# Two sets of gate and up weight tiles instead of one in the first feed-forward product

### Which function is being tuned?

```python
xq = _ste(x, axis=-1)              # rounded to 255 levels per token
w1q = _ste(w_gate_up, axis=-1)     # the same per output row
gate_up = jnp.einsum('bsh,oh->bso', xq, w1q)
gate, up = (gate_up[..., :I], gate_up[..., I:])
h = jax.nn.silu(gate) * up
hq = _ste(h, axis=-1)
w2q = _ste(w_down, axis=-1)
return jnp.einsum('bsi,oi->bso', hq, w2q)
```

### What does the change do?

The four tiles become pairs. A helper issues the transfers of one block into set `ib % 2`; block 0 is issued ahead of the loop, and block `ib + 1` ahead of the matmuls of block `ib`. The transfers of a block wait for the matmuls and evictions of the block two before, and each set counts on a semaphore of its own (LB, LF).

```diff
+            w1g = [es.enter_context(nc.sbuf_tensor(f"s5_w1g{i}", [128, 16 * 512], BF16, is_transpose_dest=True)) for i in range(2)]
...
+            def emit_w1_batch(ib):
+                wb = ib % 2
+                ww = ([(sPE, pe_blk[ib - 2]), (sDVE, ev_blk[ib - 2])]
+                      if ib >= 2 else [])
                 for hc in range(16):
-                    p.add("sync", lambda e, ib=ib, hc=hc: e.dma_start(
-                        out=w1g[:, hc * 512:(hc + 1) * 512],
+                    p.add("sync", lambda e, ib=ib, hc=hc, wb=wb: e.dma_start(
+                        out=w1g[wb][:, hc * 512:(hc + 1) * 512],
                         in_=w1q_st[ib * 512:(ib + 1) * 512, hc * 128:(hc + 1) * 128],
-                        transpose=True), waits=(ww if hc == 0 else []), inc=LB, inck=16)
...
+                        transpose=True), waits=(ww if hc == 0 else []), inc=LBF[wb], inck=16)
...
+                t_wl[ib] = p.add("sync", lambda e, ib=ib, wb=wb: e.dma_start(
+                    out=sb1u[wb][:], in_=bass.AP(s1d_t, DFF + ib * 512, [[0, 128], [1, 512]])),
+                    inc=LBF[wb], inck=16)
+
+            emit_w1_batch(0)
+            for ib in range(NIB):
+                if ib + 1 < NIB:
+                    emit_w1_batch(ib + 1)
+                wb = ib % 2
                 for tb in range(ONT):
                     gi = unit % 2
-                    mwg = [(LB, t_wl), (LA, t_qxT)]
+                    mwg = [(LBF[wb], t_wl[ib]), (LA, t_qxT)]
...
+                pe_blk[ib] = sPE.n
+                ev_blk[ib] = ev_h[unit - 1][1]
```

More of the change, by code:

```diff
@@ L753, in build_nc @@
             qxT = es.enter_context(nc.sbuf_tensor("s5_qxT", [128, 16 * OS], BF16, is_transpose_dest=True))
[L754 to L757, removed]
+            w1g = [es.enter_context(nc.sbuf_tensor(f"s5_w1g{i}", [128, 16 * 512], BF16, is_transpose_dest=True)) for i in range(2)]
+            w1u = [es.enter_context(nc.sbuf_tensor(f"s5_w1u{i}", [128, 16 * 512], BF16, is_transpose_dest=True)) for i in range(2)]
+            sb1g = [es.enter_context(nc.sbuf_tensor(f"s5_sb1g{i}", [128, 512], F32)) for i in range(2)]
+            sb1u = [es.enter_context(nc.sbuf_tensor(f"s5_sb1u{i}", [128, 512], F32)) for i in range(2)]
             gd = [es.enter_context(nc.sbuf_tensor(f"s5_gd{i}", [128, 512], F32)) for i in range(2)]
@@ L765, in build_nc @@
             THB = [TA, TB]
+            LBF = [LB, LF]
             for hc in range(16):
@@ L776, in build_nc @@
             st_h = {}
-            pe_ib = 0
+            pe_blk = {}
+            ev_blk = {}
+            t_wl = {}
             unit = 0
-            for ib in range(NIB):
-                ww = [(sPE, pe_ib), (sDVE, ev_h[unit - 1][1])] if ib >= 1 else []
+            def emit_w1_batch(ib):
+                wb = ib % 2
+                ww = ([(sPE, pe_blk[ib - 2]), (sDVE, ev_blk[ib - 2])]
+                      if ib >= 2 else [])
                 for hc in range(16):
-                    p.add("sync", lambda e, ib=ib, hc=hc: e.dma_start(
-                        out=w1g[:, hc * 512:(hc + 1) * 512],
+                    p.add("sync", lambda e, ib=ib, hc=hc, wb=wb: e.dma_start(
+                        out=w1g[wb][:, hc * 512:(hc + 1) * 512],
@@ L784, in build_nc @@
                         in_=w1q_st[ib * 512:(ib + 1) * 512, hc * 128:(hc + 1) * 128],
-                        transpose=True), waits=(ww if hc == 0 else []), inc=LB, inck=16)
-                    p.add("sync", lambda e, ib=ib, hc=hc: e.dma_start(
-                        out=w1u[:, hc * 512:(hc + 1) * 512],
+                        transpose=True), waits=(ww if hc == 0 else []), inc=LBF[wb], inck=16)
+                    p.add("sync", lambda e, ib=ib, hc=hc, wb=wb: e.dma_start(
+                        out=w1u[wb][:, hc * 512:(hc + 1) * 512],
@@ L788, in build_nc @@
                         in_=w1q_st[DFF + ib * 512: DFF + (ib + 1) * 512,
                                    hc * 128:(hc + 1) * 128],
[L790 to L796, removed]
+                        transpose=True), inc=LBF[wb], inck=16)
@@ new lines, in emit_w1_batch @@
+                p.add("sync", lambda e, ib=ib, wb=wb: e.dma_start(
+                    out=sb1g[wb][:], in_=bass.AP(s1d_t, ib * 512, [[0, 128], [1, 512]])),
+                    inc=LBF[wb], inck=16)
+                t_wl[ib] = p.add("sync", lambda e, ib=ib, wb=wb: e.dma_start(
+                    out=sb1u[wb][:], in_=bass.AP(s1d_t, DFF + ib * 512, [[0, 128], [1, 512]])),
+                    inc=LBF[wb], inck=16)
+            emit_w1_batch(0)
[3 more added lines that the diff above has]
+                wb = ib % 2
@@ L802, in build_nc @@
                     for hc in range(16):
-                        t_mg = p.add("tensor", lambda e, gi=gi, hc=hc, tb=tb: e.matmul(
+                        t_mg = p.add("tensor", lambda e, gi=gi, hc=hc, tb=tb, wb=wb: e.matmul(
                             pg[gi][:], qxT[:, hc * OS + tb * 128: hc * OS + (tb + 1) * 128],
-                            w1g[:, hc * 512:(hc + 1) * 512],
+                            w1g[wb][:, hc * 512:(hc + 1) * 512],
                             start=(hc == 0), stop=(hc == 15)),
@@ L811, in build_nc @@
                     for hc in range(16):
-                        t_mu = p.add("tensor", lambda e, gi=gi, hc=hc, tb=tb: e.matmul(
+                        t_mu = p.add("tensor", lambda e, gi=gi, hc=hc, tb=tb, wb=wb: e.matmul(
                             pu[gi][:], qxT[:, hc * OS + tb * 128: hc * OS + (tb + 1) * 128],
-                            w1u[:, hc * 512:(hc + 1) * 512],
+                            w1u[wb][:, hc * 512:(hc + 1) * 512],
                             start=(hc == 0), stop=(hc == 15)),
                             waits=(mwu if hc == 0 else []), inc=(sPE if hc == 15 else None))
-                    pe_ib = t_mu
-                    t_gd = p.add("vector", lambda e, gi=gi, tb=tb: e.scalar_tensor_tensor(
+                    t_gd = p.add("vector", lambda e, gi=gi, tb=tb, wb=wb: e.scalar_tensor_tensor(
                         out=gd[gi][:], in0=pg[gi][:], scalar=sx_all[:, tb:tb + 1],
-                        in1=sb1g[:], op0=ALU.mult, op1=ALU.mult),
+                        in1=sb1g[wb][:], op0=ALU.mult, op1=ALU.mult),
                         waits=[(sPE, t_mg)] + ([(sACT, ev_h[unit - 2][2])] if unit >= 2 else []),
@@ L825, in build_nc @@
                         waits=[(sDVE, t_gd)], inc=sACT)
-                    t_ud = p.add("vector", lambda e, gi=gi, tb=tb: e.scalar_tensor_tensor(
+                    t_ud = p.add("vector", lambda e, gi=gi, tb=tb, wb=wb: e.scalar_tensor_tensor(
                         out=ud[gi][:], in0=pu[gi][:], scalar=sx_all[:, tb:tb + 1],
-                        in1=sb1u[:], op0=ALU.mult, op1=ALU.mult),
+                        in1=sb1u[wb][:], op0=ALU.mult, op1=ALU.mult),
                         waits=[(sPE, t_mu)], inc=sDVE)
```

### What does the profiler show before the change?

The page is one execution under the profiler, slowest core; times in us unless marked ns, Lnnn a source line. Parts: engine busy times, 40 slices in busy tenths (PEclk is TensorE's granted clock), DMA queues, the critical chain, the costliest instruction groups (busy, mean ns, idle before and its releaser), DMA issues. The chain is left out here.

```text
span 9231.9 us, 59339 instructions; the slowest of 8 cores (8670.0 to 9231.9 us)
## 1 busy us (share of the span) xinstructions
PE 4348.5 (47%) x18064; PEld 1819.2 (20%) x18432; DVE 2452.5 (27%) x2655; ACT 1946.1 (21%) x2103; POOL 541.5 (6%) x964
## 2 busy tenths in 40 slices
PE   0019999621212212121158747557677670036366
PEld 0004444200000000000022213223233230013133
DVE  7400000032333333234443321112222125501011
ACT  4401111132323222233355510000000003300000
POOL 0101111100000000000000001000000000000000
PEclk9999999855656565555589979788888885568688
DMA  5543222276767666666531122321111112253543
GB/s 197 204 109 107 77 78 75 61 65 66 69 67 70 68 70 67 67 77 127 108 88 42 42 98 78 79 53 35 46 42 39 49 36 107 102 118 99 115 100 88
DMA packets 927118, 758.42 MB, mean 82 GB/s; under 512 B 730080, under 2 KB 829152, under 8 KB 894944
## 3 DMA queue, kind: packets, MB, share of 16 engines
q1 hardware_dynamic: 862176, 530.08, 34.5%
q0 software_dynamic: 64640, 224.51, 6.4%
HBM read 372.53 MB, written 224.45 MB: 65 GB/s over the span
## 5 line engine op out<-in xcount | busy, mean ns | idle before, releaser
L616 PE MATMUL s_ot<-s_pt,s_VT 128*128 128x512 bf16 x1280 | 575.5, 450 | 2094.7 <-DVE s_pt L660 1246.9
L370 PE MATMUL s_ps<-s_xnT,s_wqb 128*128 128x512 bf16 x5018 | 1102.3, 380 | 654.5 <-DVE s_wqb L358 649.1
L951 PE MATMUL s5c_pd<-s5c_w2s,s5c_qhT 128*128 128x512 bf16 x2760 | 622.9, 386 | 971.8 <-DMA s5c_sb<-s2d 968.8
L803 PE MATMUL s_pg<-s_w1g,s_qxT 128*128 128x512 bf16 x2759 | 658.2, 390 | 575.9 <-DMA s_sb1u<-s1d 572.5
L650 ACT ACTIVATE s_pt<-s_ssp 128x1024 bf16<-128x1024 f32 x640 | 646.7, 1017 | 739.0 <-PE s_ssp L646 722.1
L370 PEld LDWEIGHTS s_ps<-s_xnT,s_wqb 128*128 128x128 bf16 x5120 | 501.5, 98 | 1254.8 <-issue 652.4
L455 DVE TENSOR_REDUCE s_am<-s_wt 128x1 f32<-128x2048 f32 (+1 forms) x104 | 297.4, 2860 | 1392.5 <-DMA s_wt<-w 1392.5
L812 PE MATMUL s_pu<-s_w1u,s_qxT 128*128 128x512 bf16 x2760 | 632.4, 379 | 3.0
L528 ACT ACTIVATE s_qn<-s_ti 128x512 bf16<-128x512 int32 (+1 forms) x416 | 304.5, 742 | 1554.7 <-DVE s_ti L519 1553.9
L616 PEld LDWEIGHTS s_ot<-s_pt,s_VT 128*128 128x128 bf16 x1280 | 136.4, 107 | 2508.3 <-issue 2459.5
L624 PE MATMUL s_dn<-s_pt,ones_bb 128*128 128x512 bf16 x1225 | 557.6, 455 | 0.0
(11 more groups left out here) (83 smaller groups left out, 3272.2 us busy)
## 6 DMA issues: line engine op xcount, KB each, us to landing
s_wt<-w SPq DMA_DIRECT2D x88, 1024.0 KB, 18.8
s_x<-x SPq DMA_DIRECT2D x64, 1024.0 KB, 4.9
s_wqf<-wqkv SPq DMA_DIRECT2D x768, 64.0 KB, 2.3
w1q_st<-s_qn POOLq DMA_DIRECT2D x88, 512.0 KB, 14.0
s_wt<-w SPq DMA_DIRECT2D x16, 2816.0 KB, 25.1
kqvT<-s_kq POOLq DMA_DIRECT2D x320, 128.0 KB, 2.2
w2q_st<-s_qn POOLq DMA_DIRECT2D x16, 1408.0 KB, 14.8
h_st<-s_hb POOLq DMA_DIRECT2D x176, 128.0 KB, 2.0
```

What stands on the lines that cost most here:

```text
L370: t_mm = p.add("tensor", lambda e, bank=bank, bi=bi, dc=dc, tb=tb: e.matmul(ps2[bank][:], wqb[bi][:, dc * 128:(dc + 1) * 128], xnT[:, dc * ...
L616: t = p.add("tensor", lambda e, kc=kc, nk=nk, bi=bi, pb=pb, ka=kaddr(kc): e.matmul(pot[pb][:], VT[bi][:, ka:ka + 128], ptall[:, kc * 512:( ...
L803: t_mg = p.add("tensor", lambda e, gi=gi, hc=hc, tb=tb: e.matmul(pg[gi][:], qxT[:, hc * OS + tb * 128: hc * OS + (tb + 1) * 128], w1g[:, h ...
L951: t_md = p.add("tensor", lambda e, di=di, bi=bi, ic=ic, tt=tt: e.matmul(pd5[di][:], qhT[:, ic * 1024 + tt * 128: ic * 1024 + (tt + 1) * 12 ...
```

### How fast was the old version?

| what | value |
|---|---|
| median of 3 runs | 9565.03 us |
| lowest and highest run | 9233.58 and 9617.81 us |
| the profiled execution, its own time | 9233.58 us |
| its span (slowest core, core 2) | 9231.9 us |
| spans of the 8 cores in it | 8670.0 to 9231.9 us |
| PE busy | 4348.5 us, 47% of the span |
| DVE busy | 2452.5 us, 27% |
| ACT busy | 1946.1 us, 21% |
| DMA moved | 758.42 MB, mean 82 GB/s |

### What did the forecast say?

In the touched stage TensorE was taken as the limit while it has weights, otherwise the weight transfers one after the other. 471.8 + 17 = 489 us saved, 9233.6 - 489 = 8745 us, range 8680 to 9090 us.

### Faster or slower?

Faster: a run takes 5.3% less time than it did.

The changed kernel took 8769.6 us (median of 14 runs, 8491.6 to 9178.2) against 9538.9 us for the kernel before (median of 14, 9216.5 to 9729.3). The ratio of the two on record is 0.947, with a 95% interval of 0.9403 to 0.9538: the change makes the kernel faster by 5.3%, which of 9233.6 us is 489 us. The medians lie 769 us apart, because the runs of either kernel fall into groups and the medians stand in different ones: six runs before took 9216.5 to 9270.4 us and seven after 8724.1 to 8778.3 us, some 500 us less, but eight before took 9533.8 us or more.

The account below looks back on a forecast made before the run.

Parts of the forecast that it names:

- 471.8 us of waits: TensorE's ten waits for weights in the touched stage, all but the first block's, 47 us each, predicted to vanish.
- 17 us of slow starts: First 16 matmuls after each of ten waits take 5.2 us, not 3.6 us or less; about 1.7 us each saved.
- the slowest core gains the whole 489 us: All cores do the same work, so the slowest was to gain all 489 us of waits and slow starts.
- The transfers had room: A block's 46 us of weight transfers would hide under 112 us of its matmuls, even at twice their length.
- The way to the other side: Granted clock drops in the unbroken stretch; matmuls take twice their 1230 us, about 9990 us in all; slower given 0.03.

### Why was the prediction right?

**The main cause.** Ten times the kernel let TensorE stand idle for 47 us while the next block's gate and up weights were brought in by 32 transposing transfers. Issued a block ahead, they run beside the 110 us of the block's matmuls and all ten waits are gone: on core 7 the waits fell from 564.6 us in eleven to 102.2 us in one, and the stage from 1709.7 to 1214.6 us. It is the lead that does it. With both tile sets kept but each block's transfers issued only behind the block before, the stage took 1702.5 to 1725.5 us, as before the change. The Trainium skill, "DMA: Bandwidth & Descriptors", section "Rules for kernel authors", gives the same advice (issue early, compute, wait late); these runs agree, with 47 us of wait against none.

**The sum.** I forecast 471.8 us of waits and 17 us of slow starts, 489 us in all, and 8745 us; the measured ratio of 0.947 makes 489 us of the 9233.6 us from which the forecast started, that is 8744 us. On core 7 the stage's saving of 495 us is made of 564.6 - 98.2 = 466 us of waits ahead of blocks 1 to 10 and 495 - 466 = 29 us of faster matmuls.

**What was luck in it.** That forecast and ratio meet at 489 us is partly chance, since the ratio's interval makes it 427 to 551 us. So is the median of 8769.6 us beside 8745: the forecast started from 9233.6 us, the lowest of three runs, while the median before, over 14 runs, was 9538.9 us and fell by 769 us, of which the stage's 495 us explain a part. I also held that the slowest core gains the whole 489 us. In the profiled executions it did not: core 2, the slowest in both, gained 355 us in the stage (1711.7 to 1356.7 us), because its granted clock dipped, and began the stage 455 us earlier (at 5455.5 instead of 5910.5 us), ahead of all that the change touches.

**The slow starts were sized too small.** I put them at 1.7 us each from a single block. Step by step on core 7, the first 16 matmuls of the eleven blocks took 25 us more than eleven usual steps of 3.45 us before the change, 2.3 us each, and 2.7 us more, once, after it. That is 22 us for the ten starts; most of the other 6 us were six steps of 4.20 us in block 0, at a granted clock of 0.82. In a wait the clock stands at 0.50, its 1.2 GHz level, and a block begins there before it gets back to 1.00, 2.4 GHz. The windows of core 7 of the kernel before, in the wait ahead of block 1 and from its first matmul at 5519.58 us on, show it (the last three numbers: granted clock, DMA share, GB/s):

```profile
5510.00:5515.00 5.00, 0.00 (x0) 0.00 (x0) 0.00 (x0) 0.00 (x0) 0.00 (x0) 0.50 0.43 97
...
5520.00:5525.00 5.00, 5.00 (x18) 1.97 (x17) 0.00 (x0) 0.00 (x0) 0.00 (x0) 0.73 0.01 3
5525.00:5530.00 5.00, 5.00 (x25) 2.28 (x24) 2.19 (x3) 0.63 (x1) 0.00 (x0) 1.00 0.01 2
```

**The transfers had room, as argued.** I held that 46 us of transfers would hide under 112 us of matmuls even at twice their length. With every weight issued twice the stage stayed at 1213.4 to 1214.8 us on all eight cores; issued three times, about 130 us, ten waits of 18 us came up on core 7 and it grew to 1412.6 us. With ten of the eleven loads left out it was 1213.6 to 1214.6 us at full clock, so hidden transfers cost nothing that shows. What is left is TensorE itself: 352 steps of 16 matmuls at 3.45 us make 1214 us.

**The way to the other side did not come about.** I named a fall of the clock to its lower level over 1200 us of unbroken matmuls. Six of eight cores held 1.00 through the stage in the profiled execution, and all eight with the weights issued twice. Cores 2 and 3 of the changed kernel were granted 0.89 on average, in stretches of 0.81 between stretches near 1.00, and took 1357 us for the stage, 143 us more. The window of core 2's stage (last three numbers as above):

```profile
5455.00:6813.00 1358.00, 1349.28 (x5505) 583.57 (x5619) 384.09 (x525) 111.44 (x176) 94.39 (x175) 0.89 0.21 52
```

The same two cores ran slowly ahead of it too: core 2's attention output product, which the change does not touch, had a median matmul of 437 ns against 379 ns before. So the dip is not one of this stage alone, and the lowest of core 2's successive windows of 115 us in it had 0.80, where the feared level of 1.2 GHz is 0.50. Such dips cost time all the same, and what brings them on was not tried.

### What carries over to other kernels?

A wait of the busiest engine for a transfer is worth its whole length when the engine's own work between two waits is longer than the transfer; compare the two from the timeline before building anything, here 46 against 112 us. A second buffer is only the permission; the gain comes from issuing the next block's transfers before this block's work: with both tile sets but without that lead, nothing was gained. Add to the waits what the engine loses in getting back to full clock behind each, here 2 us beside 47.

### What did the runs show of the hardware that was not expected?

- Cores finish far apart though each does the same amount of work: 8149 to 8490 us in one execution of the change, and 8481 to 9275 us in one with the weights issued three times. It comes ahead of the touched stage, whose matmuls began at 5910 us on core 2 and at 5355 us on core 7 of the same execution before. There VectorE waited 1392.5 us for the float weights on core 2 and 868.3 us on core 7, and a load of 1 MB of them took 18.8 and 12.1 us to land (medians). Core 7 of the run with the weights issued three times had 1586.9 us and 20.7 us, and began at 6223 us. Cores 0 and 1, 2 and 3, 4 and 5, 6 and 7 go together in it. What makes a pair slow was not tried.
- The transposing transfers seem to be paced by their issue, which no run varied. In the kernel before, on core 2, one follows another on the sync queue every 1.30 us, 1.26 us of it the issuing instruction, at 128 KB each (512 rows of 128 bf16) about 100 GB/s, with the DMA engines busy for 0.41 of a wait; beside the matmuls of the change a block's set still took 42 us.
